# A new planned order of every engine's operations, own times for eight graphs, and another order of the first transfers

## The edit

All planned times are replaced. The graphs' starts lie 40.7 us apart instead of 46.1, and the order of the operations within a round is another on all four engines. Graphs 0 to 3 and 28 to 31 no longer use START + TIMES but a list of their own (OWN), one time for each operation. columns0 to columns2, which ran ahead of z0 and st1 of the first graph, become operations col0, col1 and col2 with a place of their own in VectorE's order; by graph 0's list col1 and col2 come after st1 (159.86, 163.16 and 165.37). The transfers at the start are issued in another order, x before adjacency for each of the first four graphs and between the weights; later the adjacency and x of a graph are loaded as before. No operation's arithmetic, shape or engine is changed.

```diff
         TIMES = {
-            "PE": (("mt", 23.7), ("hT0", 32.11), ("pj0", 37.45), ("rw0", 45.57), ("ou0", 60.78), ("hT1", 66.42),
-                ("k", 67.6), ("q", 67.65), ("S0", 71.91), ("S1", 80.87), ("tz0", 82.89), ("v", 89.08),
-                ("tz1", 92.34), ("tz2", 102.75), ("su0", 108.1), ("tz3", 109.41), ("su1", 111.36), ("wo", 112.85),
-                ("hT2", 118.93), ("xl0", 118.97), ("xl1", 118.97), ("rwa1", 122.62), ("rwa0", 124.13),
-                ("tz2_1", 133.77), ("tz2_0", 139.95), ("s2_1", 140.36), ("s2_0", 143.09), ("pj3", 156.61),
-                ("rw3", 161.07), ("tz2b", 168.28), ("ou3", 172.19), ("rw4", 204.11), ("tz3b", 213.7),
-                ("ou4", 215.23)),
...
+            "PE": (("hT0", 108.09), ("pj0", 111.28), ("mt", 112.14), ("rw0", 113.8), ("ou0", 123.91),
+                ("hT1", 130.62), ("k", 138.16), ("q", 138.3), ("S0", 140.19), ("tz0", 144.94), ("S1", 148.55),
+                ("v", 151.6), ("tz1", 153.65), ("su0", 158.72), ("tz2", 158.74), ("tz3", 162.11), ("su1", 168.58),
+                ("wo", 170.12), ("hT2", 179.85), ("xl1", 181.07), ("xl0", 181.22), ("rwa1", 185.51),
+                ("rwa0", 186.63), ("tz2_1", 193.21), ("tz2_0", 198.49), ("s2_1", 198.69), ("s2_0", 201.44),
+                ("pj3", 209.71), ("rw3", 216.96), ("tz2b", 222.38), ("ou3", 229.28), ("rw4", 258.3),
+                ("tz3b", 262.87), ("ou4", 268.67)),
+            "DVE": (("col0", 63.29), ("st0", 90.11), ("z0", 119.83), ("ri0", 123.87), ("ad0", 129.49),
+                ("st1", 129.62), ("z1_1", 140.21), ("z1_0", 140.29), ("z1_3", 140.85), ("rc0", 144.11),
+                ("z1_2", 145.01), ("rc1", 147.11), ("z1_4", 148.96), ("z1_5", 149.65), ("z1_6", 157.95),
+                ("z1_7", 158.46), ("rc2", 158.65), ("rc3", 161.29), ("col1", 170.17), ("col2", 177.73),
+                ("aw", 178.55), ("st2", 178.57), ("xv1", 183.46), ("xv0", 185.49), ("z2_1", 185.95),
+                ("z2_0", 186.65), ("rc2_1", 188.94), ("rc2_0", 194.06), ("ev2_1", 198.36), ("ev2_0", 201.42),
+                ("mn1", 205.66), ("mn0", 207.84), ("el1", 209.6), ("el0", 209.69), ("z3", 220.69), ("ad3", 229.73),
+                ("st3", 230.24), ("c4", 258.28), ("z4", 261.33), ("ad4", 269.09)),
...
-        START = (0.0, 46.17, 91.83, 137.97, 184.17, 230.34, 276.54, 322.63, 368.78, 414.84, 460.97, 507.08, 553.17,
...
+        START = (0.0, 40.91, 81.6, 122.38, 163.12, 203.92, 244.6, 285.3, 326.03, 366.69, 407.38, 448.19, 488.85,
...
+        OWN = {
+            0: (46.43, 116.96, 97.42, 123.06, 158.31, 163.12, 164.91, 166.81, 167.31, 173.33, 172.02, 170.01, 175.51,
...
+        ONCE = ("col0", "col1", "col2")
+        nth = {name: n for n, name in enumerate(name for who in TIMES for name, _ in TIMES[who])}
+        tau = {name: time for who in TIMES for name, time in TIMES[who]}
+
+        def planned(name, g):
+            return round(OWN[g][nth[name]] if g in OWN else START[g] + tau[name], 2)
+
         def turns(who):
-            for _, g, name in sorted((START[g] + tau, g, name) for name, tau in TIMES[who] for g in range(G)):
-                yield name, g
+            for _, g, _, name in sorted((planned(name, g), g, tau[name], name) for name, _ in TIMES[who] for g in range(G)):
+                if g == 0 or name not in ONCE:
+                    yield name, g
 
 
         at = {}
         for who in TIMES:
             count = [0 for s in SLOTS]
             for name, g in turns(who):
-                count[g % len(SLOTS)] += 1
+                if name not in ONCE:
+                    count[g % len(SLOTS)] += 1
                 at[name, g] = count[g % len(SLOTS)]
 
 
 
 
-        tau = {name: time for who in TIMES for name, time in TIMES[who]}
         banks, emptied, held_by, free_at = {}, {}, {}, [-1e9] * 8
         for name, g in turns("PE"):
-            now, mine = START[g] + tau[name], []
+            now, mine = planned(name, g), []
             emptied[name, g] = []
             for n, taker in FILLS.get(name, ()):
                 if n == TWO:
@@ -196,7 +304,7 @@
                     mine.append(k)
                     if k in held_by and held_by[k] not in emptied[name, g]:
                         emptied[name, g].append(held_by[k])
-                    held_by[k], free_at[k] = (taker, g), START[g] + tau[taker] + 1.0
+                    held_by[k], free_at[k] = (taker, g), planned(taker, g) + 1.0
 
...
         @block.sync
         def _(sp):
-            def load(g):
+            def load_adj(g):
                 s = g % len(SLOTS)
                 if g >= len(SLOTS):
                     sp.wait_ge(pool_steps[s], at["masks", g - len(SLOTS)])
                 sp.dma_start(adj_in[s][:], adj_v[g]).then_inc(adj_loaded[s], 16)
+
+            def load_x(g):
+                s = g % len(SLOTS)
                 if g >= len(SLOTS):
                     sp.wait_ge(dve_steps[s], at["ad0", g - len(SLOTS)])
                 sp.dma_start(x_in[s][:], x_v[g]).then_inc(x_loaded[s], 16)
@@ -238,22 +349,27 @@
             def weight(dst, src, semaphore):
                 sp.dma_start(dst, src.rearrange("(c p) n -> p c n", p=P)).then_inc(semaphore, 16)
 
-            load(0)
+            load_x(0)
+            load_adj(0)
             weight(w0_sb[:, :, 0:D], w0, w0_in)
+            load_x(1)
+            load_adj(1)
             weight(wq_sb[:], wq, qkvo_in)
             weight(wk_sb[:], wk, qkvo_in)
-            load(1)
+            load_x(2)
+            load_adj(2)
             weight(wv_sb[:], wv, qkvo_in)
             weight(wo_sb[:], wo, qkvo_in)
+            load_x(3)
+            load_adj(3)
             for half in range(2):
                 weight(w1_sb[:, :, half, 0:D], w1[:, half * D:(half + 1) * D], w1_in)
             weight(w2_sb[:, :, 0:D], w2, w2_in)
-            for g in range(2, len(SLOTS)):
-                load(g)
             for g in range(G):
                 s = g % len(SLOTS)
                 if g + len(SLOTS) < G:
-                    load(g + len(SLOTS))
+                    load_adj(g + len(SLOTS))
+                    load_x(g + len(SLOTS))
                 sp.wait_ge(dve_steps[s], at["ad4", g])
                 sp.dma_start(out_v[g], x_run[s][:]).then_inc(stored[s], 16)
             for s in SLOTS:
...
             for name, g in turns("DVE"):
                 s = g % len(SLOTS)
                 made = None
-                if (name, g) == ("z0", 0):
+                if name == "col0":
                     columns0()
-                if (name, g) == ("st1", 0):
+                elif name == "col1":
                     columns1()
+                elif name == "col2":
                     columns2()
-                if name in ("st0", "st1", "st2", "st3"):
+                elif name in ("st0", "st1", "st2", "st3"):
                     layer = int(name[-1])
                     if layer:
                         dve.wait_ge(dve_steps[s], at[(None, "ad0", "aw", "ad3")[layer], g])
```

More of the change, by code:

```diff
@@ L117, in four_graph_layers @@
         TIMES = {
[26 rows of a table removed]
-        }
-        START = (0.0, 46.17, 91.83, 137.97, 184.17, 230.34, 276.54, 322.63, 368.78, 414.84, 460.97, 507.08, 553.17,
-            599.32, 645.4, 691.51, 737.64, 783.74, 829.83, 875.9, 922.0, 968.14, 1014.22, 1060.38, 1106.46, 1152.61,
-            1198.84, 1244.98, 1291.11, 1337.29, 1383.46, 1429.71)
[27 rows of a table added]
+        }
+        START = (0.0, 40.91, 81.6, 122.38, 163.12, 203.92, 244.6, 285.3, 326.03, 366.69, 407.38, 448.19, 488.85,
+            529.56, 570.26, 610.97, 651.69, 692.39, 733.1, 773.84, 814.48, 855.25, 895.89, 936.56, 977.21, 1018.07,
+            1058.7, 1099.35, 1139.98, 1180.78, 1221.5, 1261.91)
+        OWN = {
[96 rows of a table added]
+        }
         ONE, TWO = 1, 2
```

## The program it belongs to

```python
h = relu(layernorm(x));  x = x + L0(h, W, a, adj)               # GAT: softmax over axis 1, leaky_relu of the output
h = relu(layernorm(x));  x = x + L1(h, adj, Wq, Wk, Wv, Wo)     # 8-head masked attention, relu, then Wo
h = relu(layernorm(x));  x = x + L2(adj, h, W1, ..., W2, ...)   # two GAT layers, 4 heads with elu, then 1 head
h = relu(layernorm(x));  x = x + L3(h, adj, w_src, w_dst, b)    # attention with the values h themselves
```

## Baseline

| what | value |
| --- | --- |
| median of 3 runs (lowest, highest) | 1453.38 us (1452.5, 1453.49) |
| profiled execution, its time | 1452.4 us |
| profiled execution, its span | 1450.5 us |
| busy: PE / PEld / ACT / DVE / POOL | 1283.9 / 1041.5 / 1016.7 / 962.1 / 856.2 us |
| PE busy and granted clock, 0 to 50 us | 18.20 us, 0.80 |
| PE busy and granted clock, 50 to 100 us | 35.46 us, 0.86 |
| PE busy and granted clock, 1000 to 1250 us | 232.93 us, 1.00 |
| PE busy and granted clock, 1350 to 1400 us | 40.61 us, 0.93 |
| PE busy and granted clock, 1400 to 1451 us | 24.60 us, 0.73 |

### Its profile

How to read it: one execution, slowest core, us unless ns; L and a number is a source line. 1 busy time by engine, 2 the same in 40 slices (tenths; PEclk the granted TensorE clock), 3 DMA queues, 4 the chain that set the end, 5 groups by cost and what they waited for, 6 DMA issues and landing times.

```text
span 1450.5 us, 26303 instructions
## 1 busy us (share of the span) xinstructions
PE 1283.9 (89%) x8384; PEld 1041.5 (72%) x8384; DVE 962.1 (66%) x3896; ACT 1016.7 (70%) x2785; POOL 856.2 (59%) x1873
## 2 busy tenths in 40 slices
PE   2678999999999999999999999999999999999864
PEld 1566777777777777777777777777777777777753
DVE  3255767776667767766676776667677666677643
ACT  1566777787777778777777777777777777777732
POOL 2455567566556756655666665566666656666531
PEclk8799999999999999999999999999999999999977
DMA  6000000000000000000000000000000000000000
GB/s 185 1 1 1 8 17 23 23 23 23 23 10 14 22 23 23 23 23 17 7 23 23 23 23 23 23 1 23 23 23 23 23 23 1 23 22 9 9 8 14
DMA packets 30266, 30.91 MB, mean 21 GB/s; under 512 B 1969, under 2 KB 29745, under 8 KB 30129
## 3 DMA queue, kind: packets, MB, share of 16 engines
q1 hardware_dynamic: 28544, 27.53, 6.1%
q10 hardware_dynamic: 1584, 1.71, 0.5%
HBM read 20.84 MB, written 8.39 MB: 20 GB/s over the span
## 4 chain that ended last, share of the span: by engine, by line
PE 83%; DVE 6%; ACT 4%; POOL 3%; issue 2%; DMA 0%; POOLq 0%; DVEq 0%; SPq 0%
PE ps L378 13%; PE ps L390 12%; PE ps L479 8%; PE ps L438 8%; PE ps L506 8%; PE ps L497 8%; PE ps L397 7%; PE ps L451 5%; PE ps L467 4%; PE ps L430 4%; PE ps L416 4%; PE ps L384 3%; DVE val L770 3%; POOL hn L329 2%; ACT hT L561 1%
## 5 line engine op out<-in xcount | busy, mean ns | idle before, releaser
L307 POOL TENSOR_SCALAR z<-z,rec 128x256 f32<-128x256 f32 x768 | 354.9, 483 | 133.4 <-DVE rec L747 104.2
L609 ACT ACTIVATE z<-z,neg_max 128x256 f32<-128x256 f32 x512 | 253.0, 497 | 32.1 <-DVE neg_max L741 32.1
L378 PE MATMUL ps<-ident,z 128*128 128x128 f32 x1792 | 241.2, 278 | 21.9 <-POOL z L307 10.7
L378 PEld LDWEIGHTS ps<-ident,z 128*128 128x128 f32 x1792 | 203.2, 142 | 65.4 <-issue 34.2
L741 DVE CUSTOM_DVE_ANT_0 z<-ps,mask_n 128x256 f32<-128x256 f32 x512 | 187.2, 415 | 46.8 <-PE ps L378 30.9
L677 DVE CUSTOM_DVE_ANT_0 z<-ps,mask_t 128x256 f32<-128x256 f32 x384 | 142.5, 421 | 107.9 <-PE ps L384 107.9
L533 ACT ACTIVATE z<-z,cols 128x256 f32<-128x256 f32 x320 | 137.6, 497 | 44.4 <-DVE neg_max L684 44.4
L479 PE MATMUL ps<-w_sb,hT 128*128 128x260 f32 x512 | 122.0, 392 | 24.8 <-ACT hT L561 24.8
L597 ACT ACTIVATE pT<-ps 128x1024 f32<-128x1024 f32 x128 | 129.3, 1011 | 16.0 <-PE ps L467 14.1
L479 PEld LDWEIGHTS ps<-w_sb,hT 128*128 128x128 f32 x512 | 96.1, 193 | 45.3 <-DVE neg_max L684 29.6
L603 ACT ACTIVATE z<-z,neg_max 128x256 f32<-128x256 f32 x256 | 126.3, 498 | 0.2
(11 more groups left out here) (88 smaller groups left out, 2780.8 us busy)
## 6 DMA issues: line engine op xcount, KB each, us to landing
adj_in<-in_adj SPq DMA_DIRECT2D x32, 256.0 KB, 3.1
x_in<-in_x SPq DMA_DIRECT2D x32, 256.0 KB, 3.2
out<-x_run SPq DMA_DIRECT2D x32, 256.0 KB, 2.2
w_sb<-in_L_gnn_W SPq DMA_DIRECT2D x3, 256.0 KB, 12.1
w_sb<-in_L_gnn_W SPq DMA_DIRECT2D x1, 512.0 KB, 13.5
a_bc<-in_L_gnn_a ACTq DMA_DIRECT2D x2, 128.0 KB, 5.1
att_bc<-in_L_gnn_att_src ACTq DMA_DIRECT2D x1, 256.0 KB, 6.5
wq_sb<-in_L_gnn_Wq SPq DMA_DIRECT2D x1, 256.0 KB, 7.5
```

What stands on the lines that cost most here:

```text
L307: made = op.tensor_scalar(z[s][:, h % 4, t, :], z[s][:, h % 4, t, :], factor(h, t), 0.0, ALU.mult, ALU.add)
L378: done = tr(halves(b)[:, m, t * P:(t + 1) * P], z[s][:, h % 4, t, m * P:(m + 1) * P], ident[:])
L609: made = fn(z[s][:, h % 4, t, :], z[s][:, h % 4, t, :], ACT.Exp, scale=-1.0, bias=neg_max1[s][:, h, t:t + 1], accum_out=sum1[s][:, h, t:t ...
```

## Forecast, written ahead of the run

The prediction took TensorE to bound the steady part, at about 42 us a graph with 2.76 us of waits. Its terms summed as 1453 - 56 (steady) - 7 (start) - 3 (end) = 1387 us, 8 in 10 between 1355 and 1422.

## Measured

Change in run time: -6.1%.

The kernel after takes 1364.06 us (four runs, 1362.36 to 1365.02) against 1452.94 us before: ratio 0.9389 (95% interval 0.9372 to 0.9405), 88.9 us less. Its profiled execution has a span of 1363.3 us.

The account below looks back on a forecast made before the run.

Parts of the forecast that it names:

- terms for the start and the end: Outside the steady part: about 7 us less at the start and about 3 us less at the end.
- The steady term: Steady part: about 2.0 of TensorE's 2.76 us of waits a graph go, over 28 graphs 56 us.
- the five gaps: TensorE, steady part: other graphs' work fills hT1 to k, q to S0, hT2 to xl, xl to rwa, ou0 to hT1.
- the wait for normalised rows: TensorE, ou0 to hT1: 5.3 us needed with idle engines, covered by su1, pj3 and wo lasting about 6.2 us.
- The rival, slower engines blocking each other: Tighter VectorE, ScalarE, GpSimd chains and four slots raise TensorE's waits to 3.3 us a graph, about 1468 us; slower 0.09.
- The stretch named: Start: first graph's ou0 ends at 27.5 us, st1 begins at 35.45 behind columns1 and columns2; st1 now runs first.
- the other half of the term: Start: inputs loaded earlier, which with st1 run first gives about 7 us less.
- The end: Last graphs: delayed operations of graphs 28 to 30 fill graph 31's gaps, its own chain stays; about 3 us less.

## Afterwards

### Why the prediction came out where it did

**The time.** 1387 us was forecast, with 1355 to 1422 as range; 1364.06 was measured, 88.9 us less than before instead of 66. The main cause is the new periodic order of the operations on all four engines together: with it alone in the kernel before, the time was 1396.43 us, 57.0 us less, and TensorE's waits fell from 2.76 to 0.56 us a graph. Beside it, the own times of the first four graphs are worth 17.8 us (1381.87 us without them) and those of the last four 10.6 us (1374.64 us without them). With the old transfers put back the kernel took 1365.21 us, which is no difference. Together 57.0 + 17.8 + 10.6 = 85.4 of the 88.9 us. For the rest the later place of col1 and col2 is the candidate, which no run tried by itself: on the periodic times ou0 of the fifth graph starts at 191.3 us with it and the new transfers, at 196.4 us without them. The forecast was 23 us off, and most of that lies in its terms for the start and the end: 10 us together, where the starts of ou0 show 27.5 us (19.6 up to the fifth graph's, 7.9 behind the last graph's).

**The steady term held: 56 us forecast, about 60 measured.** The prediction put it as 2.0 us of TensorE's waits, in each of 28 rounds, filled with other graphs' work. The waits fell by 2.20 us, and a round from 42.19 to 39.94 us; 27 rounds together, from the fifth graph to the last, became 59.7 us shorter. The 57.0 us of the periodic order alone are another sum that only lies close by: there these rounds gave 62.3 us, and the stretches ahead of them and behind them became 6.0 us longer.

**Four of the five gaps were misread.** The prediction named five gaps of TensorE and the work of other graphs that would fill each. It took the wait for normalised rows to be that between ou0 and hT1, the transpose for layer 1, and filled it with su1, pj3 and wo. Before, five operations already lay there (su0, tz3, pj3, su1, rw4). The trace before has the wait at hT0, the transpose for layer 0, directly behind ou4 and rwa0: nm0 may overwrite its slot's rows only after ou4 of the graph four before it. ou3 and S1 fill it after the change. The prediction also had tz3b and tz2b put newly between xl and rwa; they lay there before. What cost 0.6 us there was that TensorE ran xl0, xl1 while VectorE took xv1 first; the new order has xl1 first on both. S0's 0.3 us, which hT2 between q and S0 was to cover, stayed: before, rw3 and mt lay there and covered as much. Between hT1 and k, where rw3 and rw4 were to fill a gap, wo lay before and k did not wait; now it waits 0.25 us. Only S0 between hT2 and xl did what was forecast. That the term came out right is in part luck, as the sum went by the waits' total and not by the gaps named.

**Why filling gaps is not enough.** Three moves of TensorE's operations in the old order (hT2 ahead of S0, xl1 ahead of xl0, ou3 ahead of hT0) took away the three waits, and the kernel took 1463.75 us, 11.0 us more than before: hT2 then waited 0.8 us for its rows, S1 0.7 us until ScalarE had emptied the PSUM bank that hT0 had filled just ahead of it, and other transposes 0.3 to 0.6 us each. With two moves (xl1 ahead of xl0, hT0 behind S1) and ScalarE's matching eviction of hT0 moved along it took 1446.66 us: two waits of together 1.6 us went, new ones of 0.6 and 0.2 us came at S1 and tz0, and a round was 0.34 us shorter.

In these traces an operation that feeds another one over VectorE, ScalarE or GpSimd, or leaves it its PSUM bank, needs TensorE work of a certain length between the two; a piece of work taken for one gap is missing in another. From the end of wo to hT2 it takes 4.85 us: in the three moves k, q, rw3 and mt were 4.05 us of it and 0.80 us was wait; in the kernel after hT2 starts 4.84 us after wo and does not wait. So the new order gains by meeting these lengths at once, and these few moves did not. Whether it takes the new order of all four engines is argued and not shown: no run had TensorE's new order with the old orders of the others. The planned times also choose the PSUM banks, and what the other choice of banks is worth was not measured apart from the order. In the Trainium skill, "PSUM — Partial Sum Buffer", section Engine vs sequencer instructions, the queues of ScalarE, VectorE and GpSimd are strictly first in, first out, and matmuls start in program order. The traces agree: VectorE stood idle for 1.51 us for xl1 with xl0 already done, as xv1 came first in its order.

**The rival, slower engines blocking each other, did not come true, but small changes to the new order can cost much.** The prediction's way to slower was that the denser chains on the other three engines and the four slots would raise TensorE's waits to 3.3 us a graph, for 1468 us. In the kernel after they are 0.56 us. With hT0 put back directly behind ou4 and xl directly behind hT2 in the new order, the kernel took 1543.4 us, 179 us more. TensorE's waits were 5.0 us a round: 2.2 us are those of the two operations put back, 2.6 us two new ones for VectorE, which now gets the results of S0 and xl at about the same time. The lower clock, which the rival did not have, cost about 2.7 us a round more.

**The start was sized at 7 us and brought 18 to 20.** TensorE's idle time in the first 200 us fell by 18.3 us, and ou0 of the fifth graph starts 19.6 us earlier. The stretch named, from the end of ou0 of the first graph to its st1, shrank from 7.9 to 1.4 us, which is the 6.5 us meant. But it was no wait for late weights, as the prediction had it: before, VectorE computed columns1 and columns2 almost without a break from 28.78 to 35.4 us. Loading the inputs earlier, the other half of the term, was worth nothing that can be told (1365.21 us with the old transfers). The larger part was left out of the sum: graph 1 now runs inside graph 0's gaps (its pj0 starts at 27.8 instead of 56.2 us before). TensorE's clock is no shown part of it. From 20 to 40 us 1.00 was granted instead of 0.61, and the first k took 1.97 us instead of 3.75; but with only the last four graphs' own times taken out, where the first four run in the order of the kernel after, 0.77 was granted there, and TensorE was busy for 165.3 of the first 200 us, against 165.0.

**The end was sized at 3 us and brought 8 to 11.** It is 10.6 us against the kernel with the last four graphs on periodic times, and 7.9 us against the kernel before from ou0 of the last graph on. Delayed operations of graphs 28 to 30 do fill the gaps of graph 31, as was said, but the prediction held the last graph's own chain to be fixed. It was not. On the periodic times (the kernel with the last four graphs' own times taken out) hT2 of the last graph waited 4.15 us and its rw4 6.83 us:

```profile
1303.30 1.11 PE L532 MATMUL ps<-ident,hn 128*128 128x128 f32 x4 [4.15 <-POOL hn L445]
...
1358.84 0.66 PE L500 MATMUL ps<-ident,cols 128*128 128x128 f32 x2 [6.83 <-DVE cols L919]
```

With own times they are:

```profile
1300.13 0.66 PE L532 MATMUL ps<-ident,hn 128*128 128x128 f32 x4 [1.00 <-POOL hn L445]
...
1349.97 0.66 PE L500 MATMUL ps<-ident,cols 128*128 128x128 f32 x2 [2.92 <-DVE cols L919]
```

From hT2 to rw4 of the last graph it is 49.8 us instead of 55.5, although ou0 of that graph even starts 2.4 us later than on the periodic times (1252.5 instead of 1250.1 us). What exactly in the last graphs' order makes this chain shorter was not taken apart.

### What to carry to other kernels

Where engines run fixed orders over several items in flight, add up the waits of the engine that bounds a round: that total is about what a new order can give in the steady part (2.25 of 2.76 us here). Then order the engines together, by the measured length of each way out of the bounding engine and back, the emptying of PSUM banks included; in the two trials here, moving single operations mostly moved the wait. Give the first and last items an order of their own: it was worth 17.8 and 10.6 us here. At the start the periodic order held the second graph's work back until 56.9 us, where its own times ran it inside the first graph's gaps from 27.8 us on.

### What the hardware showed

Waits of less than 2 us were followed by a fall of TensorE's clock. In the new order with hT0 put back directly behind ou4 and xl directly behind hT2, waits of 0.71, 0.90 and 1.71 us within some 9 us were followed in 21 of 22 rounds by a stretch mostly at the lower level (0.57 granted on the mean from 712 to 720 us), and ou4's matmuls took 556 ns on the mean of the 22 rounds instead of 380 ns. In the first of the 22 rounds the same three waits came and the clock stayed at 1.00 (230 to 246 us), so these waits do not settle it alone; what else decided was not found. In the kernel before, with single waits of at most 1.0 us, the granted clock was 1.00 throughout the steady part. So the waits cost more than their own length: about 2.7 of the 7.9 us by which a round grew are the lower clock. The Trainium skill, "TensorE: Matmul & The Clock Gate", section A second HAM failure mode: psum-queue depth-cycling, tells of a kernel in which frequent short idle times between groups of matmuls make the clock swing between its two levels; the trace of this kernel agrees, with 1.00 and 0.57 in one round.
